# A graph network on one core: two PSUM banks for each order of the sort's running ranks, and loop bodies of four groups in place of eight

## What was changed

In the sort, even and odd tiles use different PSUM banks for each order (four banks in place of two). A bank that is used by every second tile must be brought up by two tiles: the opposite triangle of the tile before the last in the same bank, and a product with all ones (scaled by the same mask) for the tile between. The masks and one-hot rows are kept in 8 buffers in place of 4, and ScalarE makes a third mask.

In layers 0, 1 and the two SAGE passes the loop body is written out for NRING = 4 groups in place of 8. The tables keep 8 (LONG). Layer 3 keeps rings of 8 buffers and a body of 8 groups on SyncE, GpSimd, ScalarE and TensorE; on VectorE it has a loop over halves within the loop, with a body of 4 groups whose buffers are addressed by register.

```diff
-NRING = 8
+NRING = 4
+LONG = 8
@@ sort_edges
-    M = 4
+    M = 8
     before = sb("before_r", [P, M, P], BF16)
     after = sb("after_r", [P, M, P], BF16)
+    every = sb("every_r", [P, M, P], BF16)
...
-    ps_rank = [ctx.enter_context(nc.psum_tensor(f"ps_rank{k}", [P, 512], FP32)) for k in range(2)]
+    ps_rank = [[ctx.enter_context(nc.psum_tensor(f"ps_rank{k}_{b}", [P, 512], FP32)) for b in range(2)] for k in range(2)]
...
             def mask(i, c):
-                wait(act, used, fix(i, c, RING) - M + 1)
+                wait(act, used, fix(i, c, RING) - M + 3)
...
+                act.activation(every[:, c % M, :], t["ones"][:, :], ACT.Copy, scale=keep).then_inc(masks, 1)
...
             def one_hot(i, c):
                 r, tile = c % M, fix(i, c, RING)
-                wait(dve, used, tile - M + 1)
+                wait(dve, used, tile - M + 3)
...
-                    dve.tensor_tensor_reduce(junk[:, k, :], hotw[:, c % M, k, :], ps_rank[k][:, 0:NW], 1.0, 0.0, ALU.mult,
+                    dve.tensor_tensor_reduce(junk[:, k, :], hotw[:, c % M, k, :], ps_rank[k][c % 2][:, 0:NW], 1.0, 0.0, ALU.mult,
                                              ALU.add, pos[:, c % RING, k:k + 1]).then_inc(taken, 1)
...
             def ranks(i, c):
                 tile, r = fix(i, c, RING), c % M
-                pe.wait_ge(masks, tile * 2 + 2)
-                for k in range(2):
+                pe.wait_ge(masks, tile * 3 + 3)
+                for k in range(2):
+                    add = lambda part, at: pe.matmul(ps_rank[k][c % 2][:, 0:NW], part[:, at % M, :], hotw[:, at % M, k, :], start=False, stop=True,
+                                                     skip_group_check=True)
+                    wait(pe, taken, (tile - 2) * 2 + k + 1)
+                    if not isinstance(tile, int) or tile >= 2:
+                        add(after, c - 2)
+                    if not isinstance(tile, int) or tile >= 1:
+                        add(every, c - 1)
                     pe.wait_ge(hot, tile * 2 + k + 1)
-                    pe.matmul(ps_rank[k][:, 0:NW], before[:, r, :], hotw[:, r, k, :], start=False, stop=True,
-                              skip_group_check=True).then_inc(rank, 1)
-
-            def totals(i, c):
-                tile, r = fix(i, c, RING), c % M
+                    add(before, c).then_inc(rank, 1)
                 pe.wait_ge(lohot, tile + 1)
-                pe.matmul(ps_node[:, 0:NW], hotp[:, r, :], hotw[:, r, 0, :], start=False, stop=False)
-                for k in range(2):
-                    pe.wait_ge(taken, tile * 2 + k + 1)
-                    ins = pe.matmul(ps_rank[k][:, 0:NW], after[:, r, :], hotw[:, r, k, :], start=False, stop=True,
-                                    skip_group_check=True)
-                ins.then_inc(used, 1)
+                pe.matmul(ps_node[:, 0:NW], hotp[:, r, :], hotw[:, r, 0, :], start=False, stop=False).then_inc(used, 1)
...
-            steps(pe, [(2, totals), (1, ranks), (4, count_late)], 0, NT, RING)
+            steps(pe, [(1, ranks), (4, count_late)], 0, NT, RING)
@@ load_tables: NRING becomes LONG in fix() and steps()
@@ layer 3
+class Octet:
+    def __init__(self, i, half=None):
+        self.i, self.half = i, half
+
+    def count(self, c, ring):
+        return self.i * (LONG // ring) + (0 if self.half is None else self.half * (LONG // 2 // ring)) + c // ring
+
+    def place(self, c):
+        if self.half is None:
+            return c % LONG
+        x = c % LONG
+        if isinstance(self.half, int):
+            return (x + self.half * (LONG // 2)) % LONG
+        return self.half * (LONG // 2) + x if x < LONG // 2 else self.half * -(LONG // 2) + x
+
+
+def octets(eng, stages, lo, hi, halves=False):
+    longest = max(lag for lag, _ in stages)
+    head = -(-(longest + LONG) // LONG) * LONG
+    body = LONG // 2 if halves else LONG
+
+    def at(s):
+        return (Octet(s // LONG, s % LONG // body), s % body) if halves else (Octet(s // LONG), s % LONG)
+    for s in range(lo, min(lo + head, hi)):
+        for lag, f in stages:
+            if s - lag >= lo:
+                i, c = at(s)
+                f(i, c - lag)
+    first = (lo + head) // LONG
+    full = max(first, (hi - 1) // LONG)
+    if full > first:
+        with eng.Fori(first, full) as i:
+            if halves:
+                with eng.Fori(0, 2) as half:
+                    for u in range(body):
+                        for lag, f in stages:
+                            f(Octet(i, half), u - lag)
+            else:
+                for u in range(body):
+                    for lag, f in stages:
+                        f(Octet(i), u - lag)
+    for s in range(min(full * LONG, hi), hi + longest):
+        for lag, f in stages:
+            if lo <= s - lag < hi:
+                f(Octet(full), s - lag - full * LONG)
+
+
 def group(i, c):
-    return i * NRING + c
+    return i.count(c, 1) if isinstance(i, Octet) else i * NRING + c
...
+def slot(i, c, ring):
+    if ring == LONG:
+        p = i.place(c)
+        return slice(p, p + 1) if isinstance(p, int) else bass.ds(p, 1)
+    return slice(c % ring, c % ring + 1)
...
-            steps(dve, [(5, edge_logits), (3, split_terms), (6, weigh), (4, lambda i, c: largest(i, c, (0, 1))), (7, lambda i, c: divide(i, c, 0)),
+            octets(dve, [(5, edge_logits), (3, split_terms), (6, weigh), (4, lambda i, c: largest(i, c, (0, 1))), (7, lambda i, c: divide(i, c, 0)),
                         (11, lambda i, c: norm.shifts(dve, i, c)), (6, own_loops), (4, lambda i, c: largest(i, c, (2, 3))), (4, tops),
-                        (7, lambda i, c: divide(i, c, 1)), (9, residual), (2, place)], 0, z.ng, NRING)
+                        (7, lambda i, c: divide(i, c, 1)), (9, residual), (2, place)], 0, z.ng, halves=True)
```

More of the change, by code:

```diff
@@ L394, in _ @@
             for k in range(2):
-                pe.matmul(ps_rank[k][:, 0:NW], zeros[:, 0:P], zeros[:, 0:NW], start=True, stop=True)
+                for b in range(2):
+                    pe.matmul(ps_rank[k][b][:, 0:NW], zeros[:, 0:P], zeros[:, 0:NW], start=True, stop=True)
             pe.matmul(ps_node[:, 0:NW], zeros[:, 0:W], zeros[:, 0:NW], start=True, stop=False)
@@ L514, in one_hot @@
             def one_hot(i, c):
-                g = fix(i, c, NRING)
+                g = fix(i, c, LONG)
                 wait(dve, counted, g - 4 + 1)
@@ L525, in degrees @@
                     return
-                g, half = fix(i, c, NRING), (c // 4) % 2
+                g, half = fix(i, c, LONG), (c // 4) % 2
                 dve.wait_ge(counted, g + 1)
@@ L531, in degrees @@
                 ins.then_inc(degree, 1)
-            steps(dve, [(2, degrees), (0, one_hot)], 0, z.ng, NRING)
+            steps(dve, [(2, degrees), (0, one_hot)], 0, z.ng, LONG)
             dve.wait_ge(degree, z.ng // 4)
@@ L574, in count @@
             def count(i, c):
-                g, half, a = fix(i, c, NRING), (c // 4) % 2, c % 4 * G
+                g, half, a = fix(i, c, LONG), (c // 4) % 2, c % 4 * G
                 pe.wait_ge(hot, g + 1)
@@ L582, in count @@
                 ins.then_inc(counted, 1)
-            steps(pe, [(0, count)], 0, z.ng, NRING)
+            steps(pe, [(0, count)], 0, z.ng, LONG)
             def count_late(i):
@@ L730, in overflow @@
     sems.close()
+class Octet:
[38 more added lines that the diff above has]
+                f(Octet(full), s - lag - full * LONG)
 def group(i, c):
-    return i * NRING + c
+    return i.count(c, 1) if isinstance(i, Octet) else i * NRING + c
 def uses(i, c, ring):
-    return i * (NRING // ring) + c // ring
+    return i.count(c, ring) if isinstance(i, Octet) else i * (NRING // ring) + c // ring
+def slot(i, c, ring):
[3 more added lines that the diff above has]
+    return slice(c % ring, c % ring + 1)
 def group_rows(table):
@@ L1527, in layer3 @@
     ps = lambda name, shape=(P, 512): ctx.enter_context(nc.psum_tensor(f"l3_ps_{name}", list(shape), FP32))
-    gather = Gather(nc, z, t, sb, sems, "in", 0, dram["heads"], HR, NRING)
-    hot, not_hot, hot_t = sb("hot", [P, NRING, G, W]), sb("not_hot", [P, 2, G, W], BF16), sb("hot_t", [W, 4, G, P])
+    gather = Gather(nc, z, t, sb, sems, "in", 0, dram["heads"], HR, LONG)
+    hot, not_hot, hot_t = sb("hot", [P, LONG, G, W]), sb("not_hot", [P, 2, G, W], BF16), sb("hot_t", [W, 4, G, P])
     ident4 = sb("ident4", [P, HEADS, P], BF16)
@@ L1573, in store @@
                 x_group(sp, z, result, new, out, i, c, store=True)
-            steps(sp, [(12, store), (8, store_state), (7, load_x), (4, load)], 0, z.ng, NRING)
+            octets(sp, [(12, store), (8, store_state), (7, load_x), (4, load)], 0, z.ng)
             wait_stores(sp, z, out, 16, True)
@@ L1586, in _ @@
                                pattern=[[3, NJ], [0, W]], channel_multiplier=-1).then_inc(picked, 1)
-            steps(pool, [(10, lambda i, c: norm.power(pool, i, c)), (1, lambda i, c: gather.fetch(pool, i, c))], 0, z.ng, NRING)
```

(41 more changed lines are left out.)

## The program it belongs to

```python
x = _layernorm(x + L0(x, src, dst))          # sum of x[src] by dst, times kernel, times deg**-0.5, relu
x = _layernorm(x + L1(x, edge_index))        # edge scores from [x_src, x_dst]; weighted means by dst and by src; a gate between them
x = _layernorm(x + L2(x, edge_index))        # two SAGE convolutions: h[src] averaged by dst, agg @ lw.T + lb + h @ rw.T
x = _layernorm(x + L3(x, edge_index))        # attention with 4 heads: softmax over the edges of each dst, sum, relu, fc
```

## Baseline

| | |
|---|---|
| median of 3 runs | 7774.34 us |
| profiled execution | 7775.29 us, span 7773.5 us |
| TensorE (PE) busy | 6042.2 us (78%), 35365 matmuls |
| VectorE (DVE) busy | 5658.8 us (73%) |
| ScalarE (ACT) busy | 3553.9 us (46%) |
| GpSimd (POOL) busy | 5021.1 us (65%) |
| instruction DMA queues | 333 packets, 2.73 MB and 84 packets, 1.38 MB |

### Its profile

The page is one execution under the profiler, slowest core; times in us unless marked ns, Lnnn a source line. Parts: engine busy times, 40 slices in busy tenths (PEclk is TensorE's granted clock), DMA queues, the critical chain, the costliest instruction groups (busy, mean ns, idle before and its releaser), DMA issues. The chain is left out here.

```text
span 7773.5 us, 152763 instructions
## 1 busy us (share of the span) xinstructions
PE 6042.2 (78%) x35365; PEld 4200.9 (54%) x35365; DVE 5658.8 (73%) x21265; ACT 3553.9 (46%) x10992; POOL 5021.1 (65%) x4761
## 2 busy tenths in 40 slices
PE   4666666666457999687777778677799989999996
PEld 1222222222145666465555556577688877777775
DVE  7888888888567888577777777344466659888895
ACT  2333333333104666466666666222366655555553
POOL 4777777777627777576666665577666655555552
PEclk9877778778658999788888888899899989999998
DMA  7000000000006888687777776688799975555663
GB/s 266 27 1 1 1 1 1 1 1 1 6 1 190 260 255 256 192 218 197 205 199 199 204 198 181 179 228 231 194 254 254 255 204 168 164 164 161 167 172 101
DMA packets 694485, 1156.97 MB, mean 149 GB/s; under 512 B 144186, under 2 KB 376986, under 8 KB 694068
## 3 DMA queue, kind: packets, MB, share of 16 engines
q1 hardware_dynamic: 535060, 883.12, 39.2%
q0 software_dynamic: 159008, 269.75, 14.6%
HBM read 758.93 MB, written 393.94 MB: 148 GB/s over the span
## 5 line engine op out<-in xcount | busy, mean ns | idle before, releaser
L412 PE MATMUL ps_rank<-hotw,after_r 128*128 128x448 bf16 x1568 | 675.6, 436 | 673.3 <-DVE pos L343 650.5
L438 POOL DMA_INDIRECT edges_dst<-carry_r,idx x784 | 771.4, 984 | 325.5 <-issue 211.8
L343 DVE CUSTOM_DVE_ANT_0 junk<-hotw,ps_rank 128x448 f32<-128x448 bf16 x1568 | 908.6, 616 | 94.0 <-PE ps_rank L403 84.1
L309 ACT ACTIVATE before_r<-before,other_edge 128x128 bf16<-128x128 bf16 x784 | 314.6, 401 | 1388.9 <-PE ps_rank L412 1372.3
L835 POOL TENSOR_TENSOR l_rstd<-l_rstd,pow 112x4 f32<-112x4 f32 x336 | 414.8, 1235 | 819.7 <-DVE l_rstd L830 817.4
L438 POOL DMA_INDIRECT edges_src<-carry_r,idx x784 | 771.4, 984 | 238.9 <-issue 235.9
L412 PEld LDWEIGHTS ps_rank<-hotw,after_r 128*128 128x128 bf16 x1568 | 156.2, 100 | 1301.8 <-DVE pos L343 1301.8
L846 ACT ACTIVATE l_new<-l_res,l_shift,l_rstd 112x128 f32<-112x128 f32 x1344 | 553.5, 493 | 223.6 <-DVE l_shift L840 216.5
L869 POOL DMA_INDIRECT l_rows_in<-heads_rows,l_idx_in x448 | 556.4, 1242 | 132.2 <-issue 125.5
L869 POOL DMA_INDIRECT l_rows_in<-own_rows,l_idx_in x448 | 470.9, 1051 | 173.2 <-issue 154.0
L869 POOL DMA_INDIRECT l_rows_in<-in_x,l_idx_in x448 | 485.3, 1083 | 131.0 <-issue 123.8
(11 more groups left out here) (423 smaller groups left out, 18041.1 us busy)
## 6 DMA issues: line engine op xcount, KB each, us to landing
state_rows<-l_state SPq DMA_DIRECT2D x112, 469.0 KB, 4.4
heads_rows<-l2b_heads SPq DMA_DIRECT2D x112, 455.0 KB
l_late<-late_dst SPq DMA_DIRECT2D x224, 224.0 KB
x_rows<-l_new SPq DMA_DIRECT2D x224, 224.0 KB, 2.3
own_rows<-l_tab SPq DMA_DIRECT2D x112, 448.0 KB
other_rows<-l_tab SPq DMA_DIRECT2D x112, 448.0 KB
l_other<-other_rows SPq DMA_DIRECT2D x112, 448.0 KB, 7.3
l_own<-own_rows SPq DMA_DIRECT2D x112, 448.0 KB
```

The lines of the kernel that those rows point to most:

```text
L309: act.activation(before[:, c % M, :], t["before"][:, :], ACT.Copy, scale=keep).then_inc(masks, 1)
L343: dve.tensor_tensor_reduce(junk[:, k, :], hotw[:, c % M, k, :], ps_rank[k][:, 0:NW], 1.0, 0.0, ALU.mult, ALU.add, pos[:, c % RING, k:k + 1 ...
L412: ins = pe.matmul(ps_rank[k][:, 0:NW], after[:, r, :], hotw[:, r, k, :], start=False, stop=True, skip_group_check=True)
L438: pool.indirect_dma_start(dram["edges"][k], bass.IndirectOffsetOnAxis(ap=idx[:, r, k:k + 1], axis=0), carry[:, r, k, :], None, bounds_chec ...
```

## A guess before measuring

GpSimd was taken to pace the sort, within 5 us, and the layers to decide: 70 us from layer 1, 20 from layer 0, 10 from layer 3, 100 us less, 7674. Likeliest 7680 us, range 7610 to 7765.

## Measured

Run time went down by 0.55%.

The kernel after takes 7730.96 us, the median of 5 runs (7729.3 to 7734.98), against 7774.34 us (7770.68 to 7781.69, 5 runs) for the kernel before on the same chip. The ratio is 0.9945, 95% interval 0.9933 to 0.9957: 43 us less, not the 94 us that were forecast.

The account below looks back on a forecast made before the run.

Parts of the forecast that it names:

- What bounds the sort: Sort: GpSimd's indirect DMAs set the pace at 2.58 us a tile, TensorE reaching about 2.35, so it stays within 5 us.
- Layer 1: Layer 1: a body half as long stays resident and loses most instruction-fetch stalls at the jump back, giving 70 us.
- The three quarters: Layer 1: share counted of the at most 94.7 us that its overlapping stalls could give back, 70 us.
- Layer 0: Layer 0: the shorter body gives about 20 of 32.8 us of stalls at the jump back.
- Layer 3: Layer 3: halving VectorE's loop alone gives 10 us, its 36.3 us of stalls being mostly hidden behind busy TensorE.
- The strongest rival: Layers: four-group bodies still too long, jumps double and each stalls as before, 7865 us; slower was given 0.12.

## Looking back

### Why the prediction was wrong

**What bounds the sort: right.** It was forecast to stay within 5 us, as GpSimd's scatters pace it at one per 1.29 us. With the new sort alone the kernel took 7775.6 us against 7773.55, ratio 1.0003 (0.9994 to 1.0013). In the kernel with the whole change the scatters start one per 1.285 us, where it was 1.289. The wait that the second bank removes was idle time of an engine that didn't set the pace. One size was off: TensorE was put at 2.35 us a tile (458 of 500 us busy) by scaling with the number of matmuls; it was busy 348. The mean time of the matmul with the triangle masks fell from about 440 to 400 ns, as the granted clock went from 0.79 to 0.87; the rest of the difference is that the records of neighbouring matmuls overlap more (in these 500 us they add up to 569 us, of which 348 are busy time; before to 449, of which 327). Why the clock was higher is not shown. That would have mattered only if TensorE had been near the bound.

**Layer 1: right in mechanism, and the size in part by luck.** The loop body of half the length was to stay held and give 70 us, three quarters of 94.7 us of stalls; measured 70.6. VectorE had stood idle 10 times before one instruction, 71.9 us in all, once a pass of the eight-group body, and ScalarE 70.4 us; with four groups VectorE's became 9.7 us. The three quarters were a guess. That this is a fetch of instructions was an argument from the count; it is shown by the kernel before with only a hint of the jump added, which took 7682.67 us instead of 7773.55, lost those waits (5.0 and 3.6 us left) and gained 61.5 us in layer 1 and 34.5 in layer 0 with its tables. The packets agree: with 5.7 to 8.1 us a jump in layer 1, 121 packets of instructions were fetched during ten passes; with the shorter body a jump took 0.3 us, and 23 passes fetched one packet.

**Layer 0: right, a little small.** Forecast 20 us by counting only part of 32.8 us of stalls; measured 30.3, the tables included. The other engines' work hid hardly anything of VectorE's stalls there.

**Layer 3: the step that failed.** The prediction said that halving VectorE's loop there would remove some of its 36.3 us of stalls, hidden for the most part behind TensorE, and give 10 us. It cost 68.1 us, a miss of 78 us against that term, more than the whole miss of the sum (100 forecast, 42 in the traces: 101 us gained in layers 0 and 1, 9 in the rest, 68 lost here). The forecast of 94 us lay 6 below that sum, without a term for it. VectorE's wait at that place rose from 36.3 us (9 times) to 74.7 us (20 times). The argument that a body half as long stays held looked at the length of the inner loop only. The inner jump is indeed cheap (0.5 us of idle time, 257 recorded instructions from jump to jump). But the body was made half as long by a loop within the loop, and nine times the outer branch must go back ahead of the inner loop's head. That jump took up to 9.3 us. The sum put three things at nothing without a reason: the outer jump, the place of the loop in the instruction stream, and the addresses by register.

**The main cause, stated outright.** The 43 us come from shorter loop bodies that no longer wait for instructions (101 us in layers 0 and 1, 9 in the rest), less what layer 3 lost. Layer 3 took back 68 of these 110 us because VectorE had to fetch instructions at each outer jump, and that hung on where the loop's head lay in the instruction stream: with only the head placed, the same kernel took 7654.58 us instead of 7730.96, layer 3 took 77.2 us less, the wait fell from 74.7 to 8.2 us, the outer jump took 0.32 us, and the packets of instructions during nine passes fell from 45 to none. Against the kernel before, the placed loop is idle 28.1 us less at that place but gains 9.1 us, so an estimate of the price of nesting and register addresses together is the other 19 us. The same loop did both: idle for up to 9.3 us at the outer jump in the kernel after, and a jump of 0.32 us when placed. A placed head alone isn't enough: the loop of 463 recorded instructions, placed in the same way, still stood idle 4.3 us on average at the jump. The expectations for these two runs reckon with blocks of instructions that an engine holds; how long a block is and how many are held, no run shows. Nor does a trace show where the head lay in the kernel after. The loss of 68 us against the kernel before has two halves. About 34 us came without the nested loop: with VectorE's loop there put back to the very body of before, layer 3 still took 1356.9 us, not 1322.6, and its sequencer paused a second time, 2.4 to 3.1 us, before the second instruction after the jump. Placing that loop's head took the second pause away, 20 us off the time (7697.34 to 7676.86) and 24.9 us off layer 3. So most of these 34 us hangs on where the loop lies. That the changed code ahead of it moved it is inferred, as no trace shows where it lay. The other 34 us is the nested loop on top of it.

**TensorE at 95% did not hide VectorE's stalls.** In layer 3 TensorE was busy 1326 of 1400 us, so stalls of VectorE were priced at about a quarter (10 of 36.3 us). But averaged over its ten passes, one pass of eight groups takes 93.7 us with 3.6 us of stall before, 100.4 with 7.5 after, and 92.7 with 0.8 when placed. The change lengthened the stall by 3.8 us a pass and the group that holds it by 3.7 us (14.7 to 18.4 us). Nothing absorbed it. The other seven groups grew by 0.4 us each, 3 us a pass. TensorE's own waits for a tile that VectorE makes (us in total, times, longest) say the same, before and after:

```profile
PE l_ps_big L1803 <- DVE l_big L1624: 36.0, 11, 5.3
PE l_ps_big L1864 <- DVE l_big L1685: 80.3, 30, 9.1
```

The first row was in the trace of before: TensorE stood still for VectorE 36.0 us in this layer, nearly the 36.3 us of VectorE's stalls, so they were not hidden. And with the loop of fixed buffers, placing its head took 19.0 us off the stalls and 24.9 us off the layer.

**What registers cost.** The addresses by register were not in the sum. Addressing one loop of eight groups through a register cost 43 us (7740.56 against 7697.34): 22 of it at the jumps, as the body grew from 463 to 517 recorded instructions, and 18 in the groups between, 0.25 us each. So the nested loop with its head placed was worth 9.1 us in layer 3 against before: it removes the stalls and pays for most of that with nesting and register work.

**The strongest rival** was that a body of four groups is still too long to be held and the jumps double (7865 us). In layers 0 and 1 the opposite held. In layer 3 the jumps did double, but the inner ones were cheap, and the outer ones cost more for the place of the loop's head.

**Left open.** The one loop of 463 recorded instructions still stalls 4.3 us a pass with its head placed. Its trace shows five packets of 8 KB fetched in each pass, and the placed nested loop's none; what decides which loop is held from pass to pass is not shown. Nor was it tried why the hint freed the loops of layers 0 and 1 but brought layer 3's only from 36.3 to 27.3 us. The hint is an instruction more in each loop and so also moves the code behind it a little; the two effects weren't separated. Between layer 3's loop of before and the same body placed 9.4 us remain; 4.3 us are the one jump forward onto the placed head, and the rest has no shown cause.

### What to carry to other kernels

Before counting on a shorter loop body, look at idle time that ends on nothing, once a pass, and find the jump that it belongs to; each jump back has its own price, and in the nested loop here the outer one cost more (up to 9.3 us) than the jump of the loop of before did (3.3 to 5.8 us). A loop whose body was that of before had a second pause of 2.4 to 3.1 us a pass after the code ahead of it was changed, and lost it when its head was placed (25 us of 34), so place the heads of hot loops and compare changes with the placement held. A stall of an engine that the others wait for in every group was paid in full here (3.8 us more stall and 3.7 us more time a pass), even beside an engine that was 95% busy; the row to read is what the busy engine itself waits for.

### What the runs showed of the hardware

- Jumps back on VectorE, from the branch to the next record of its sequencer: 0.1 to 0.4 us in the sort, the tables, the SAGE passes and layers 0 and 1 of the kernel after, where the passes of a loop fetched two packets at most in all; in layer 3 3.3 to 6.1 us for one pause, 7 to 9 us where a second followed. Layer 1's body of 443 recorded instructions paid 5.7 to 8.1 us a jump, that of 229 recorded instructions 0.3 us.
- One hint instruction at the top of each loop body gave 91 us (ratio 0.9883) in the kernel before, more than the change itself.
- The packets of 8 KB on the instruction queue q14 show which passes fetched code. In nine passes of layer 3's loop there were 45 before and 45 after, 54 with one loop unplaced, 45 with it placed, 63 with registers in it, and none with the nested loop placed. With the hint layer 1 still fetched 50 in ten passes, yet its jumps took 0.3 us. In the whole kernel there were 333 before, 221 with the hint, 137 after, and 93 after with the outer loop placed; but the total doesn't rank the times, as the one loop unplaced had 148 and was 34 us faster than the kernel after.
- With more matmuls a tile in the sort (7 for 5) TensorE was busy only 6% longer, at a mean granted clock of 0.87 and not 0.79 of full speed.
